# A selective scan with its auxiliary TensorE work between the two turns of a slot, input scalings a slot sooner, and the first pair scaled by channel tiles

### What is the reference?

```python
x = einsum('bld,ed->bel', hidden_states, in_proj_w)
xc = conv_general_dilated(x, conv_w, ..., padding=[(3, 0)], feature_group_count=512)
x = silu(xc + conv_b[None, :, None])
x_dbl = einsum('bdl,ed->bel', x, x_proj_w)
dt_low, Bm, Cm = split(x_dbl, [16, 32], axis=1)
dt = softplus(einsum('brl,dr->bdl', dt_low, dt_proj_w) + dt_proj_b[None, :, None])
A = -exp(A_log)
def step(state, inp):
    d, b, c, u = inp
    dA = exp(d[..., None] * A)
    state = state * dA + (d * u)[..., None] * b[:, None, :]
    y = einsum('bdn,bn->bd', state, c)
    return (state, y)
y = moveaxis(scan(step, state0, (dt_t, B_t, C_t, u_t))[1], 0, 2)
y = (y + D[None, :, None] * x) * silu(z)
```

### What was edited?

There are four parts.

- TensorE's loop: the turn of the next slot's first half comes first, then the work for the next batch (`project_u` in four slots instead of two, `dt_product`, `turn_dtu`, and `turn` a slot later), then the second half's turn, then `sums`. The additions of the output move by a slot as well.
- The scaling of a pair: all eight pieces on ScalarE come a slot sooner, the first two in the last slot of the pair two before, behind that slot's decays.
- From pair 25 on (seven of the last batch's eight pairs) one piece in eight goes to VectorE.
- The first pair of all is scaled by channel tiles, in pieces of 128 x 128, shared out over ScalarE, VectorE and GpSimd; its dt*u is turned into the banks of the sums (`turned`), the first turns come once tile 0 is scaled, and the first sums come in slots 1 to 4 instead of before slot 0.

```diff
--- before.py
+++ after.py
@@ -42,10 +42,11 @@
     RH, RA, RC, RD = 4, 8, 4, 3
     AHEAD = RA // 2 - 1
     R0, B0, C0, RX = 0, 32, 64, 96
-    ON_ACT = {0: (0, 1), 1: (2, 3), 2: (4, 5), 3: (6, 7)}
+    ON_ACT = {3: (0, 1), 0: (2, 3), 1: (4, 5), 2: (6, 7)}
+    SHARED = (B - 1) * PAIRS + 1
 
     def by_act(N):
-        return 3 + 8 * N
+        return 4 * E4 + 8 * N - max(0, N + 1 - SHARED)
 
     with ExitStack() as ctx:
         def sb(name, shape, dt=F32):
@@ -143,6 +144,17 @@
         def bank(p, et):
             return first[et] if p == 0 else pm
 
+        def turned(p, et):
+            return py[et] if p == 0 else pm
+
+        BY_ACT, BY_DVE, BY_POOL = ((0, 1, 2), (0, 1, 2, 6, 7)), ((3, 4, 5), ()), ((6, 7), (3, 4, 5))
+
+        def first_out(et, n):
+            return dBuT[:, 0, n % TB, 2 * et:2 * et + 2].rearrange("p g (i c) -> p g i c", i=2)[:, :, n // TB, :]
+
+        def first_in(et, n):
+            return dtuT[:, 0, n % TB, et * P:(et + 1) * P].rearrange("p (g c) -> p g c", g=2)
+
         @block.sync
         def _(sp):
             def load_ctx(p):
@@ -216,17 +228,12 @@
         def _(pool):
             pool.memset(zeros[:], 0.0).then_inc(s_z0, 1)
 
-            def scale_input(N, k):
-                p, n, tb = N // PAIRS, N % PAIRS * 2 + k // TB, k % TB
-                pool.tensor_scalar(dBuT[:, N % 2, tb].rearrange("p g (i c) -> p g i c", i=2)[:, :, k // TB, :],
-                                   dtuT[:, p % 2, tb].rearrange("p (g c) -> p g c", g=G8),
-                                   BT[:, p % 2, tb, n:n + 1], None, ALU.mult).then_inc(s_sp, 1)
-
-            def scale_first():
-                pool.wait_ge(s_dttc, E4)
+            def scale_first(et):
+                pool.wait_ge(s_dttc, et + 1)
                 pool.wait_ge(s_btc, 1)
-                for n in (6, 7):
-                    scale_input(0, n)
+                for n in BY_POOL[et // 2]:
+                    pool.tensor_scalar(first_out(et, n), first_in(et, n), BT[:, 0, n % TB, n // TB:n // TB + 1], None,
+                                       ALU.mult).then_inc(s_sp, 1)
 
             def add_relu(p, et):
                 m = E4 * p + et
@@ -240,9 +247,12 @@
                 pool.tensor_tensor(conv[:, et], dt[:, et], u[:, et], ALU.mult).then_inc(s_dtu, 1)
 
             for et in range(E4):
+                if et == 3:
+                    scale_first(0)
                 add_relu(0, et)
                 times_u(0, et)
-            scale_first()
+            for et in range(1, E4):
+                scale_first(et)
             for J in range(LAST):
                 N, et, s, p = J // E4, J % E4, J % SLOTS, J // SLOTS + 1
                 if p < B and s in (14, 17, 20, 23):
@@ -325,7 +335,14 @@
                 if p >= 2 and et == 0:
                     act.wait_ge(s_sa, by_act(PAIRS * (p - 1) - 1))
                 act.activation(dtuT[:, p % 2, :, et * P:(et + 1) * P],
-                               bank(p, et)[:].rearrange("p (t c) -> p t c", t=TB), ACT.Copy).then_inc(s_dttc, 1)
+                               turned(p, et)[:].rearrange("p (t c) -> p t c", t=TB), ACT.Copy).then_inc(s_dttc, 1)
+
+            def scale_first(et):
+                act.wait_ge(s_dttc, et + 1)
+                act.wait_ge(s_btc, 1)
+                for n in BY_ACT[et // 2]:
+                    act.activation(first_out(et, n), first_in(et, n), ACT.Copy,
+                                   scale=BT[:, 0, n % TB, n // TB:n // TB + 1]).then_inc(s_sa, 1)
 
             def scale_input(N, k):
                 p, n, tb = N // PAIRS, N % PAIRS * 2 + k // TB, k % TB
@@ -340,7 +357,8 @@
                     if N >= 2:
                         act.wait_ge(s_dbu, 2 * E4 * (N - 1))
                 for k in parts:
-                    scale_input(N, k)
+                    if k < 7 or N < SHARED:
+                        scale_input(N, k)
 
             def decays(J):
                 b, q, et = where(J)
@@ -359,19 +377,23 @@
             copy_b(0)
             for et in range(E4):
                 logs(0, et)
+            act.wait_ge(s_negA, 1)
             for et in range(E4):
                 copy_dtu(0, et)
-            scale_inputs(0, (0, 1, 2))
-            act.wait_ge(s_negA, 1)
-            for J in range(AHEAD):
-                decays(J)
+                scale_first(et)
+                if et < AHEAD:
+                    decays(et)
+            decays(AHEAD)
+            scale_inputs(1, ON_ACT[3])
             for J in range(LAST):
                 b, s, N, et = J // SLOTS, J % SLOTS, J // E4, J % E4
                 p = b + 1
-                if N + 1 < B * PAIRS:
+                if et < 3 and N + 1 < B * PAIRS:
                     scale_inputs(N + 1, ON_ACT[et])
-                if J + AHEAD < LAST:
+                if J >= 1 and J + AHEAD < LAST:
                     decays(J + AHEAD)
+                if et == 3 and N + 2 < B * PAIRS:
+                    scale_inputs(N + 2, ON_ACT[et])
                 if s == 3:
                     if b == 0:
                         act.wait_ge(s_ln, LN_VAR)
@@ -438,6 +460,13 @@
                                   dtuT[:, p % 2, tb].rearrange("p (g c) -> p g c", g=G8),
                                   BT[:, p % 2, tb, n:n + 1], None, ALU.mult).then_inc(s_sv, 1)
 
+            def scale_first(et):
+                dve.wait_ge(s_dttc, et + 1)
+                dve.wait_ge(s_btc, 1)
+                for n in BY_DVE[et // 2]:
+                    dve.tensor_scalar(first_out(et, n), first_in(et, n), BT[:, 0, n % TB, n // TB:n // TB + 1], None,
+                                      ALU.mult).then_inc(s_sv, 1)
+
             def scan(J, h):
                 j = 2 * J + h
                 dve.wait_ge(s_dA, j + 1)
@@ -483,10 +512,8 @@
             for et in range(E4):
                 series_first(0, et)
                 series_last(0, et)
-            dve.wait_ge(s_dttc, E4)
-            dve.wait_ge(s_btc, 1)
-            for k in (3, 4, 5):
-                scale_input(0, k)
+            scale_first(0)
+            scale_first(1)
             for J in range(LAST):
                 b, s = J // SLOTS, J % SLOTS
                 p = b + 1
@@ -502,8 +529,13 @@
                     series_first(p, (s - 12) // 3)
                 if p < B and s in (13, 16, 19, 22):
                     series_last(p, (s - 13) // 3)
-                if b >= 1 and 27 <= s < 31:
-                    add(b - 1, s - 27)
+                if b >= 1 and 28 <= s < 32:
+                    add(b - 1, s - 28)
+                if J % E4 == 2 and SHARED <= J // E4 + 1 < B * PAIRS:
+                    dve.wait_ge(s_dttc, E4 * B)
+                    dve.wait_ge(s_btc, B)
+                    dve.wait_ge(s_dbu, 2 * E4 * (J // E4))
+                    scale_input(J // E4 + 1, 7)
             for et in range(E4 - 1):
                 gate_sum(B - 1, et)
             for et in range(E4 - 1):
@@ -563,23 +595,27 @@
             def turn_dtu(p, et):
                 pe.wait_ge(s_dtu, E4 * p + et + 1)
                 if p == 0:
-                    pe.wait_ge(s_q, 6 * (et + 1))
+                    if et == 0:
+                        pe.wait_ge(s_btc, 1)
                 elif et == 0:
                     pe.wait_ge(s_q, 6 * E4 * (p + 1))
                 else:
                     pe.wait_ge(s_dttc, E4 * p + et)
                 for t in range(TB):
-                    last = pe.transpose(bank(p, et)[:, t * P:(t + 1) * P], conv[:, et, t * P:(t + 1) * P], ident[:])
+                    last = pe.transpose(turned(p, et)[:, t * P:(t + 1) * P], conv[:, et, t * P:(t + 1) * P], ident[:])
                 last.then_inc(s_dtt, 1)
 
             def turn_inputs(J, h):
                 N, et = J // E4, J % E4
                 j, g = 2 * J + h, 2 * et + h
-                if et == 0 and h == 0:
+                if N == 0 and h == 0:
+                    pe.wait_ge(s_sa, (3, 6, 11, 16)[et])
+                    pe.wait_ge(s_sv, (3, 6, 6, 6)[et])
+                    pe.wait_ge(s_sp, (2, 4, 7, 10)[et])
+                elif et == 0 and h == 0:
                     pe.wait_ge(s_sa, by_act(N))
-                    if N == 0:
-                        pe.wait_ge(s_sv, 3)
-                        pe.wait_ge(s_sp, 2)
+                    if N >= SHARED:
+                        pe.wait_ge(s_sv, 6 + N + 1 - SHARED)
                 if j >= RD:
                     pe.wait_ge(s_scan, j - RD + 1)
                 for t in range(TB):
@@ -589,6 +625,8 @@
             def sum_start(b, et):
                 if b >= 1:
                     pe.wait_ge(s_g, E4 * (b - 1) + et + 1)
+                else:
+                    pe.wait_ge(s_dttc, et + 1)
                 pe.matmul(py[et][:], diagD[:, et], u[:, et], start=True, stop=True,
                           skip_group_check=True).then_inc(s_y0, 1)
 
@@ -620,40 +658,39 @@
             turn_b(0)
             for et in range(E4):
                 dt_product(0, et)
-            for et in range(E4):
+            for et in range(3):
```

(33 more changed lines are left out.)

### What does the profiler show before the change?

One profiled execution on the slowest core, in us unless ns is written; L12 is line 12 of the kernel. 1 busy time (PEld: TensorE's weight loads), 2 busy tenths in 40 slices (PEclk: granted clock), 3 DMA queues, 4 the chain that ended last, 5 costly groups with the idle time before them and its releaser, 6 DMA issues. The chain is left out here.

```text
span 1671.4 us, 22127 instructions
## 1 busy us (share of the span) xinstructions
PE 1495.2 (89%) x6532; PEld 660.6 (40%) x6549; DVE 1159.9 (69%) x1693; ACT 1007.2 (60%) x1546; POOL 518.7 (31%) x324
## 2 busy tenths in 40 slices
PE   5587888888887999999998798899999999898997
PEld 2233434334443444444443343233333333344443
DVE  7788988988896522222223857798999999278875
ACT  3697988988974101111111532577878787778775
POOL 0467677678893350000003555513000000000000
PEclk7787998988998999999999989899999999999999
DMA  5200301102085276357524635453232322300000
GB/s 181 49 25 21 82 20 45 38 20 69 26 296 203 88 178 232 131 175 268 203 90 133 205 116 149 144 180 87 70 91 69 91 75 69 109 18 7 32 32 32
DMA packets 102279, 173.45 MB, mean 104 GB/s; under 512 B 15251, under 2 KB 49427, under 8 KB 101187
## 3 DMA queue, kind: packets, MB, share of 16 engines
q1 hardware_dynamic: 80678, 124.61, 24.5%
q0 software_dynamic: 6624, 23.14, 4.5%
q10 hardware_dynamic: 14912, 24.89, 4.5%
HBM read 109.29 MB, written 54.92 MB: 98 GB/s over the span
## 5 line engine op out<-in xcount | busy, mean ns | idle before, releaser
L255 POOL TENSOR_TENSOR m_hs<-m_hs,m_C 128x1024 f32<-128x1024 f32 x128 | 301.4, 2366 | 114.9 <-DVE m_hs L447 114.2
L447 DVE TENSOR_TENSOR_SCAN m_hs<-m_dA,m_d 128x512 f32<-128x512 f32 x256 | 296.9, 1204 | 51.9 <-PE m_d L586 31.9
L1772 DVE TENSOR_REDUCE a_mx<-a_s 128x2 f32<-128x1024 f32 x256 | 303.5, 1219 | 33.8 <-PE a_s L1886 30.3
L586 PE MATMUL m_d<-ident_sb,m_dBuT 128*128 128x128 f32 x1024 | 169.0, 299 | 26.0 <-ACT m_dBuT L332 14.3
L586 PEld LDWEIGHTS m_d<-ident_sb,m_dBuT 128*128 128x128 f32 x1024 | 121.8, 151 | 173.5 <-DVE m_hs L447 104.3
L353 ACT ACTIVATE m_dA<-m_dt,m_negA 128x512 f32<-128x512 f32 x256 | 170.4, 712 | 8.2 <-DVE m_hs L447 8.1
L1215 PE MATMUL e_gu<-e_w,e_xgT 128*128 x376 | 169.2, 592 | 0.0
L332 ACT ACTIVATE m_dBuT<-m_dtuT,m_BT 128x512 f32<-128x512 f32 x251 | 166.3, 712 | 0.1
L1886 PE MATMUL a_s<-ring_sb 96*128 96x512 bf16 x512 | 150.7, 384 | 3.7 <-DVE a_mx L1772 2.5
L881 ACT ACTIVATE e_sg<-e_gu 128x256 f32<-128x256 f32 x47 | 18.0, 383 | 222.9 <-PE e_gu L1215 222.9
L599 PE MATMUL m_y<-m_hs,m_fold 128*64 128x512 f32 x512 | 150.6, 669 | 1.1 <-POOL m_hs L255 1.1
(11 more groups left out here) (336 smaller groups left out, 2510.0 us busy)
## 6 DMA issues: line engine op xcount, KB each, us to landing
e_w<-in_ex_gu SPq DMA_DIRECT2D x16, 1024.0 KB, 6.6
ring_sb<-qk_dram SPq DMA_DIRECT2D x64, 192.0 KB, 3.1
xg_dram<-zeros_sb SPq DMA_DIRECT2D x2, 6016.0 KB, 28.5
e_xg<-xg_dram ACTq DMA_DIRECT2D x47, 256.0 KB, 2.6
yg_dram<-e_yo ACTq DMA_DIRECT2D x47, 256.0 KB, 2.0
m_C<-c_dram SPq DMA_DIRECT2D x64, 128.0 KB, 2.9
m_dt<-m_dt SPq DMA_DIRECT2D x64, 128.0 KB, 2.4
e_w<-in_ex_dn SPq DMA_DIRECT2D x16, 512.0 KB, 8.3
```

Of the source, the lines that this page charges most:

```text
L255: pool.tensor_tensor(hs[:, J % RH], hs[:, J % RH], C2[:, N % RC].unsqueeze(1).broadcast_to([P, 2, L]), ALU.mult).then_inc(s_hc, 1)
L447: dve.tensor_tensor_scan(hs[:, J % RH, h], dA[:, j % RA], pd[j % RD][:], 0.0, ALU.mult, ALU.add)\
L586: last = pe.transpose(pd[j % RD][:, t * P:(t + 1) * P], dBuT[:, N % 2, t, g], ident[:])
L1772: dve.tensor_reduce(mx[:, r % 2, h * TB + 2 * c:h * TB + 2 * c + 2], psc[c][:], AX.X, ALU.max)\
```

### What were the times without the change?

| what | value |
|---|---|
| time, median of 3 | 1674.93 us (1672.12 to 1676.95) |
| profiled execution | 1673.17 us |
| its span | 1671.4 us |
| TensorE busy (matmul) | 1495.2 us, 89% |
| VectorE busy | 1159.9 us, 69% |
| ScalarE busy | 1007.2 us, 60% |
| GpSimd busy | 518.7 us, 31% |
| TensorE clock granted, mean of the span | 0.944 of full speed |

### Faster or slower?

The edit saved 2.5% of the run time.

| | before | after |
|---|---|---|
| median of 4 runs | 1675.88 us (1672.12 to 1676.95) | 1633.03 us (1629.96 to 1637.5) |
| ratio | | 0.975, 95% interval 0.9722 to 0.9778 |
| span of the profiled execution | 1671.4 us | 1628.1 us |
| mean granted TensorE clock | 0.944 | 0.961 |

What follows compares the result with a forecast made beforehand. The prediction took the selective-scan stage to hold back all that follows on the core; 9 us at the start, 13 us in the middle and 3 us in the last batch gave 1674.9 - 25 = 1650 us, between 1639 and 1664.

Steps and rivals of the forecast that it cites:

- 9 us at the scan's start: Before the first scans: one scaled tile suffices, first scan at 52 us instead of 59.37, first sums moved; 9 us counted.
- 13 us in the middle: Middle of the scan: 25.6 us of waits for turned inputs in 27 places, half counted as saved, 13 us.
- 3 us in the last batch: Last batch: ScalarE busy 29.94 of 30 us; seven pieces of about 0.64 us go to VectorE at 0.57 us; 3 us.
- the first sums leaving the way of the second scan: Start: first sums, 4.88 us of TensorE, no longer precede the second scan, which came 6 us after the first.
- That the gain passes on to the total: Selective-scan stage at the kernel's head: later work starts only after it, so an earlier end passes on nearly in full.
- a way to a slower kernel: Twelve series sections: later step-size products delay logarithms, series wait about 3 us each; about 1685 us, chance of slower 0.06.

### Why the change gave 43 us where 25 were forecast

The forecast was a sum of three terms: 9 us at the scan's start, 13 us in the middle, 3 us in the last batch, 25 us in all, for 1650 us. The kernel took 1633.03 us instead of 1675.88, and the forecast's range began at 1639 us. The direction was right; the middle's term was less than half of what came, and the last batch's term did not come.

**The main cause: the waits that TensorE's order put into the preparation of the next batch.** Beside the scans of a batch VectorE computes the series of the next batch's step sizes, one for each of four channel tiles, in three batches. In the kernel before TensorE stopped at the end of each of these twelve series: nine times before a step-size product (L560) and three times before a turn of dt*u (L572). The waits from 72 to 420 us (us in total, times, longest):

```profile
PE m_misc L560 <- DVE m_ll L433: 22.8, 9, 2.5
...
PE m_misc L572 <- DVE m_ll L433: 7.9, 3, 2.6
```

The same waits were 6.0 and 3.1 us after the change. Here is one of the twelve sections, the third of batch 0, in the timeline of the kernel before (start and duration in us, engine, line, and in brackets the idle time before and what ended it; L433 is the end of the series, L560 the step-size product, L586 a turn of inputs, L599 the sums, L447 the scan):

```profile
143.63 0.73 DVE L433 COPY_PREDICATED m_ll<-m_small,m_misc 128x512 f32<-128x512 uint8 x1
144.26 2.31 DVE L447 TENSOR_TENSOR_SCAN m_hs<-m_dA,m_d 128x512 f32<-128x512 f32 x2
...
144.42 2.07 PE L560 MATMUL m_misc<-m_xdbl,m_w_dt 16*128 16x512 f32 x2 [2.53 <-DVE m_ll L433]
...
146.42 1.11 PE L586 MATMUL m_d<-ident_sb,m_dBuT 128*128 128x128 f32 x4
...
147.46 1.98 PE L599 MATMUL m_y<-m_hs,m_fold 128*64 128x512 f32 x4
147.63 1.22 DVE L447 TENSOR_TENSOR_SCAN m_hs<-m_dA,m_d 128x512 f32<-128x512 f32 x1 [1.05 <-issue]
...
149.37 1.97 PE L586 MATMUL m_d<-ident_sb,m_dBuT 128*128 128x128 f32 x8
...
150.59 1.22 DVE L447 TENSOR_TENSOR_SCAN m_hs<-m_dA,m_d 128x512 f32<-128x512 f32 x1 [1.75 <-PE m_d L586]
```

The engines in the stretch behind the series' end (busy us of TensorE's matmuls, TensorE's weight loads, VectorE, ScalarE and GpSimd, each with its instructions, then granted clock, DMA share and GB/s):

```profile
144.50:151.00 6.50, 6.50 (x18) 2.99 (x18) 3.70 (x4) 4.35 (x8) 5.02 (x4) 0.50 0.17 43
```

The product waits until the series ends. TensorE has stood still for 2.53 us by then, and the granted clock behind it is 0.50, the lower of its two levels (1.2 of 2.4 GHz): the product takes 2.07 us and the sums 1.98 us, where at the higher level the same rows take 1.12 and 1.08 us. Product, turn, sums and turn run one behind the other, and the scans at 147.63 and 150.59 us come 1.05 and 1.75 us late. (The profile names no releaser for the first of them; the turn ahead of it ends at 147.53 us.) After the change the same section reads (L455 is the end of the series, L592 the product, L622 a turn of inputs, L476 the scan):

```profile
131.00 0.75 DVE L455 COPY_PREDICATED m_ll<-m_small,m_misc 128x512 f32<-128x512 uint8 x1
...
131.22 1.11 PE L622 MATMUL m_d<-ident_sb,m_dBuT 128*128 128x128 f32 x4
...
131.65 4.53 DVE L476 TENSOR_TENSOR_SCAN m_hs<-m_dA,m_d 128x512 f32<-128x512 f32 x4
...
132.27 1.17 PE L592 MATMUL m_misc<-m_xdbl,m_w_dt 16*128 16x512 f32 x2
```

The next slot's first turn stands ahead of the product, the product finds its series ended and takes 1.17 us, and four scans run without a gap. Batch 0 behind its first five slots, batch 1 and batch 2 became 9.7, 9.7 and 10.0 us shorter, 29.4 us in all.

The new order does this at the lower clock too. In the first section of the same batch after the change the product takes 2.07 us (granted clock 0.58 from 110.3 to 116.3 us), and the four scans beside it still run without a gap:

```profile
110.12 4.60 DVE L476 TENSOR_TENSOR_SCAN m_hs<-m_dA,m_d 128x512 f32<-128x512 f32 x4
...
110.28 2.07 PE L592 MATMUL m_misc<-m_xdbl,m_w_dt 16*128 16x512 f32 x2 [0.36 <-DVE m_ll L455]
```

How much of the lateness in the kernel before the lower clock made by itself, no run separates.

**It takes three pieces at once, as the runs show:** the later slot, the place between the turns, and the earlier scalings. The kernel before took 1673.6 us beside these runs. With TensorE's loop order and slots alone the time was 1657.83 us, 16 us less; the scan's turns then waited for ScalarE's scalings, 49.1 us of weight loads' waiting. With the scalings a slot sooner alone it was 1676.25 us, no gain. With both, and the old start and last batch, it was 1642.23 us, 31 us less, and the turns' waiting for scalings was 4.6 us. The later slot and the place between the turns each need the other as well. In the changed kernel with the product alone put back by a slot the time was 1675.85 us, as TensorE waited 37.0 us for the series; with TensorE's extra work put back behind the sums it was 1670.15 us, as VectorE waited 36.9 us for the logarithms.

**Step by step.**

- The start: 9 us were forecast, by a first scan at 52 us and by the first sums leaving the way of the second scan. The first scan came at 52.88 us instead of 59.37 (-6.5 us), and the first five slots took 28.4 instead of 31.1 us (-2.7 us), 9.2 us together. The number came near partly by luck, as its second part was not kept: with the old start and last batch beside both edits of the middle, the first five slots took 30.8 us and yet batch 0 took 109.7 against 109.3 us, and the last scan ended only 6.7 us later than in the changed kernel (its time was 9.2 us longer; behind the last scan the code is the same). So about 6.7 us of the nine lasted. The scan that the first sums held up, 6 us behind the first, was also not the second but the third, as the row counts two scans.
- The middle: the forecast took the scan's 25.6 us of waits for turned inputs and counted half, 13 us. This is the step that failed: 29.4 us came, and with the middle's two edits alone the last scan ended 32 us earlier than in the kernel before. VectorE's own idle time before the scan was 51.9 us by the page, of which 44.4 us went. The row that was used covers only the waits put down to turned inputs, and there was no ground for halving even that: VectorE was idle 13 us in each of batches 1 and 2 while its work stayed the same, and its idle time is now about 4 us in each. What was also missed is that TensorE often ran at its lower clock behind such a stop: six of the nine products that waited took 1.57 to 2.07 us, the other three 1.12 us.
- The last batch: 3 us were forecast for seven of ScalarE's scalings going to VectorE at 0.57 us each. The batch took 84.1 us instead of 84.4, and 83.4 us with the scalings back on ScalarE. The seven pieces took VectorE 6.8 us, not 4.0, since each began inside a GpSimd product and ended only behind it (below), and they stand between scans. VectorE's busy time in this batch is 82.4 of 84.2 us. The forecast read ScalarE as the limit and did not ask what the new work costs where it lands.
- That the gain passes on to the total: the last scan ends 38.8 us earlier and the span is 43.3 us shorter. The step holds; the other 4.5 us lie in later stages whose length differed by up to 8 us among profiled executions with that code unchanged.
- The forecast also named a way to a slower kernel: the later products would bring the logarithms late, and VectorE's series would wait 3 us in each of twelve sections. It is real but needs another place in the loop: with the extra work behind the sums it was 36.9 us in all, 3.1 us in each. Between the turns, as in the change, it is 5.6 us in four places.

### What carries over to other kernels?

In an engine that works in order, a step that waits also holds up all that is ready behind it, so put the turn that the limiting engine needs next first, and put the auxiliary step in the first slot in which its operand is finished already. When a stage's limiting engine is idle for 13 us in 118, and its work is not changed, take that idle time as the most that can be gained and ask which waits will remain, rather than halving one row of waits: here 28.2 of 45.1 us of idle time went. Moving one link of a chain can gain nothing or half until the next link is moved too: here the loop order and the scalings gave 16 and 0 us alone, 31 us together.

### What did the runs show of the hardware?

VectorE's seven scaling pieces of the last batch took 0.56 us at best and mostly 0.80 us, and one took 2.22 us. The timeline of the kernel after around the longest and around the shortest:

```profile
386.38 2.36 POOL L265 TENSOR_TENSOR m_hs<-m_hs,m_C 128x1024 f32<-128x1024 f32 x1 [0.45 <-DVE m_hs L476]
386.80 2.22 DVE L459 TENSOR_SCALAR m_dBuT<-m_dtuT,m_BT 128x512 f32<-128x512 f32 x1
```
```profile
396.54 4.89 POOL L265 TENSOR_TENSOR m_hs<-m_hs,m_C 128x1024 f32<-128x1024 f32 x2
...
398.64 0.56 DVE L459 TENSOR_SCALAR m_dBuT<-m_dtuT,m_BT 128x512 f32<-128x512 f32 x1
```

The long one began 0.42 us into a GpSimd product and ended at 389.02 us, 0.28 us behind the product's end at 388.74 us. The short one began 0.27 us before the end of the first of the two products, which took 2.37 us, and ended 0.29 us behind it. The other five began 0.52 or 0.53 us before a product's end and ended 0.27 to 0.29 us behind it. The kernel before has the same for an instruction of 16 elements a partition:

```profile
78.21 2.35 POOL L255 TENSOR_TENSOR m_hs<-m_hs,m_C 128x1024 f32<-128x1024 f32 x1 [2.87 <-DVE m_hs L447]
...
78.31 2.28 DVE L477 SCALAR_TENSOR_TENSOR m_nmr<-m_mv,m_rstd 128x16 f32<-128x16 f32 x1
```

It took 2.28 us and ended at 80.59 us, with GpSimd's product, which ended at 80.56 us. In the kernel after, the same instruction began 0.99 us before a product's end and took 1.02 us. So VectorE's instruction stood still until the GpSimd product ended, rather than going slower: wherever in a product it began, it ended the same short time behind it. The Trainium skill, "SBUF — State Buffer", section "Who interferes with whom", says that VectorE's instructions with two SBUF inputs contend with GpSimd instructions that read SBUF, and those in its two-port modes contend with GpSimd as well; the port pair that they share is an exclusive lock, held by whichever issues first for its whole instruction while the other fully blocks. The trace agrees for the instruction of the kernel before, which has two inputs in SBUF (2.28 us). The scaling pieces waited in the same way; which mode they were in no run here shows.
